# A Mamba-2 and mixture-of-experts layer on one core: three places in the order of the routing stage are changed

## The diff under test

Three calls are moved in the second stage. On VectorE `gated(0)` comes before `choose_weights(0)`. On TensorE `down(1)` comes before `turn_xn(8)`, and `up(4)` before `count(2)`. Nothing is added or left out.

```diff
--- before.py
+++ after.py
@@ -1903,8 +1903,8 @@
             normed(1)
             choose_groups(0)
             choose_experts(0)
+            gated(0)
             choose_weights(0)
-            gated(0)
             place_slots(0)
             gated(1)
             add_down(0)
@@ -2124,12 +2124,12 @@
             turn_xn(7)
             gate(2)
             logits(7)
+            down(1)
             turn_xn(8)
             add_parts(1)
             up(2)
             logits(8)
             turn_xn(9)
-            down(1)
             logits(9)
             turn_xn(10)
             count(1)
@@ -2144,8 +2144,8 @@
             gate(4)
             logits(12)
             turn_xn(13)
+            up(4)
             count(2)
-            up(4)
             logits(13)
             turn_xn(14)
             down(3)
```

## What the kernel has to compute

```python
x = x + mamba2(layernorm(x))      # (4, 512, 512) tokens; W_in, conv, SSD scan, gated RMS norm, W_out
x = x + ffn(layernorm(x))

def ffn(x):                        # 2048 tokens of 512; E = 32 experts, K = 4 of them for a token
    scores = sigmoid(x @ gate_w.T)
    sc = scores + gate_bias        # 4 groups of 8 experts; the 2 groups whose two best sum highest stay
    topk_idx = top_k(where(group kept, sc, 0), 4)
    topk_w = scores at topk_idx, divided by their sum, times 2
    buf[e, position of the token in e] = x            # at most CAP = 128 here for each expert
    ob = (silu(buf @ w1) * (buf @ w3)) @ w2
    shared = (silu(x @ shared_gate) * (x @ shared_up)) @ shared_down
    return sum_k topk_w[k] * ob[...] + shared
```

## Baseline

| | us |
|---|---|
| time, median of 3 (lowest, highest) | 1006.55 (1005.12, 1007.15) |
| the profiled execution's own time | 1005.0 |
| its span | 1003.2 |
| TensorE busy | 944.6 (94%) |
| VectorE busy | 726.0 (72%) |
| ScalarE busy | 580.0 (58%) |
| GpSimd busy | 372.5 (37%) |

### Profiler output for the unedited kernel

One profiled execution on the slowest core, in us unless ns is written; L12 is line 12 of the kernel. 1 busy time (PEld: TensorE's weight loads), 2 busy tenths in 40 slices (PEclk: granted clock), 3 DMA queues, 4 the chain that ended last, 5 costly groups with the idle time before them and its releaser, 6 DMA issues. The chain is left out here.

```text
span 1003.2 us, 21617 instructions
## 1 busy us (share of the span) xinstructions
PE 944.6 (94%) x8058; PEld 771.8 (77%) x8058; DVE 726.0 (72%) x1899; ACT 580.0 (58%) x1490; POOL 372.5 (37%) x270
## 2 busy tenths in 40 slices
PE   4988999999999999999999769989999999999995
PEld 4985887788779878877887438777778888888873
DVE  4899999999999999999998657876322222222597
ACT  0697889999999999898999911111012222222000
POOL 2144465336524543563267520766601111111000
PEclk9999999999999999999999979989999999999999
DMA  9645656574675567565847709724279999975796
GB/s 310 248 180 169 195 164 200 202 234 171 203 223 188 194 203 224 167 181 207 250 139 229 234 20 386 299 95 174 64 268 351 360 346 358 351 234 174 279 335 236
DMA packets 91699, 226.75 MB, mean 226 GB/s; under 512 B 12738, under 2 KB 29198, under 8 KB 81098
## 3 DMA queue, kind: packets, MB, share of 16 engines
q1 hardware_dynamic: 83056, 211.66, 62.9%
q0 software_dynamic: 7680, 13.31, 3.5%
q10 hardware_dynamic: 858, 0.40, 0.1%
HBM read 174.81 MB, written 62.65 MB: 237 GB/s over the span
## 5 line engine op out<-in xcount | busy, mean ns | idle before, releaser
L638 ACT ACTIVATE L<-L,cum_s 128x128 f32<-128x128 f32 x1024 | 310.4, 395 | 20.5 <-DMA L<-cum_rows 20.5
L1139 PE MATMUL bank<-xnT,win 128*128 128x131 f32 (+1 forms) x2304 | 279.9, 279 | 0.0
L1139 PEld LDWEIGHTS bank<-xnT,win 128*128 128x128 f32 x2304 | 268.2, 193 | 8.7 <-issue 8.7
L536 POOL TENSOR_TENSOR L<-L,cbm 128x2048 f32<-128x2048 f32 x32 | 145.8, 4558 | 3.9 <-ACT L L648 3.7
L1272 PE MATMUL bank<-wout,y 128*128 128x512 f32 x256 | 120.6, 616 | 7.4 <-DVE y L951 7.4
L648 ACT ACTIVATE L<-L 128x2048 f32<-128x2048 f32 x64 | 122.0, 1906 | 0.0
L799 DVE SCALAR_TENSOR_TENSOR cvx<-bank,hw,cvx 128x128 f32<-128x128 f32 x384 | 112.5, 345 | 4.5
L1958 DVE SCALAR_TENSOR_TENSOR tg<-tg,bank 128x256 f32<-128x256 f32 x32 | 13.5, 422 | 136.4 <-ACT tg L1731 136.4
L513 POOL TENSOR_TENSOR dx<-cvx,cols 128x1024 f32<-128x1024 f32 x16 | 33.8, 2110 | 190.0 <-DVE cvx L890 190.0
L1272 PEld LDWEIGHTS bank<-wout,y 128*128 128x128 f32 x256 | 48.7, 197 | 63.1 <-issue 53.7
L1653 POOL DMA_INDIRECT made_rows<-win,dest x32 | 31.2, 974 | 175.3 <-ACT win L1726 170.2
(11 more groups left out here) (255 smaller groups left out, 1527.4 us busy)
## 6 DMA issues: line engine op xcount, KB each, us to landing
L<-cum_rows SPq DMA_DIRECT2D x64, 1024.0 KB, 6.0
made_rows<-zeros SPq DMA_DIRECT2D x16, 1024.0 KB, 6.6
w1s<-in_L_ffn_w SPq DMA_DIRECT2D x32, 512.0 KB, 4.7
w3s<-in_L_ffn_w SPq DMA_DIRECT2D x32, 512.0 KB, 6.3
w2s<-in_L_ffn_w SPq DMA_DIRECT2D x32, 512.0 KB, 7.0
w1s<-made_rows SPq DMA_DIRECT2D x16, 1024.0 KB, 8.7
slot_rows<-zeros SPq DMA_DIRECT2D x16, 520.0 KB, 7.5
win<-slot_rows SPq DMA_DIRECT2D x32, 260.0 KB, 5.4
```

What stands on the lines that cost most here:

```text
L536: nc.gpsimd.tensor_tensor(piece, piece, cbm[:, n % 2:n % 2 + 1, :].to_broadcast([P, PH, P]), ALU.mult).then_inc(m_rd[q], 1)
L638: ins = nc.scalar.activation(row, row, ACT.Relu, scale=-1.0, bias=cum_s[:, n % 2, q * PH + h:q * PH + h + 1])
L1139: ins = nc.tensor.matmul(into[:, t * wide:(t + 1) * wide], win[:, k, c0 + t * P:c0 + (t + 1) * P], xnT[:, n % 2, k, HALO - halo:HALO + P], ...
```

## Measured

New time over old: 0.9947, so faster.

The kernel with the change takes 1002.18 us (median of 6, 1000.68 to 1004.13) beside 1007.56 us before (median of 6, 1005.12 to 1008.9): ratio 0.9947, 95% interval 0.9928 to 0.9966, so 3.4 to 7.3 us less. The profiled execution took 1003.4 us, above its median.

What follows compares the result with a forecast made beforehand. TensorE was taken to set the routing stage's pace, stopping for VectorE at three places. Gains of 3.26 + 2.54 + 0.5 = 6.3 us gave 1000.4 us, range 999.0 to 1003.2; faster by over 0.2% had chance 0.90.

Steps and rivals of the forecast that it cites:

- The forecast for this part: Third count: the fifth up product runs while VectorE finishes the third selection, removing a 3.26 us stop and 2.5 us slow clock.
- a clock fallen in the stop: Fifth up product behind the third count's stop: 6.28 us instead of 3.74, read as the half clock following a gap.
- The gain of the first two parts does not travel: Transpose 8 waits for normed(2), transpose 12 for normed(3): about 2 us reaches the second count, then is lost again.
- the 0.5: Transpose 12: about 0.5 us left of the first two parts' gain, since normed(3) waits for GpSimd until 660.31.
- All from there moved together: After the fifth up product: slots, scatters, fourth selection and experts all move together; later stages unchanged.
- The feared new gap: Before transpose 12: a new gap of about 1.5 us, the strongest way to the other side.
- the way to lose all: Half clock over gate(4) and up(4), 3.6 us each, giving 1007.5 us; milder, over half of one product, costs 1.7 us.
- The forecast's terms: Routing stage: 3.26 (stop before third count) + 2.54 (slow fifth up product) + 0.5 (left from first two parts) = 6.3 us.

## Afterwards

### Why the kernel became faster, and why the forecast held

In this part the stage is the routing stage, from TensorE's first transpose in it to the first expert product. Transpose 8 and transpose 12 are the first transposes of the third and the fourth batch, which wait for that batch's rows to be normed. The first two parts of the change are `gated(0)` moved on VectorE and `down(1)` moved on TensorE, the third is `up(4)`, the fifth up product.

**The main cause is one call moved on TensorE, the fifth up product set ahead of the third batch's count.** With it alone the stage took 135.48 us, with all three parts 135.47, before 141.94; the time fell by 5.0 us (ratio 0.9950) and 5.4 us (0.9947). TensorE had come to the count 3.26 us before VectorE had finished the selection that it reads, with a product behind it that did not need that count. The forecast for this part was 5.8 us, 3.26 for the stop and 2.54 for the slow product behind it; from transpose 12 to the first expert product the stage lost 6.06 us.

**Over two fifths of that are the clock, and it fell with the stop.** The forecast read the 6.28 us of the fifth up product, beside 3.74 for the same work elsewhere, as a clock fallen in the stop. The granted clock was 0.59 over this product before, and 1.00 after over it and the gate product ahead of it. Here are the kernel before and then the kernel after (columns: stretch, its length, busy time of TensorE, its weight loads, VectorE, ScalarE, GpSimd, granted clock, share of the DMA engines, GB/s):

```profile
669.90:676.30 6.40, 6.40 (x41) 6.28 (x42) 2.97 (x9) 0.00 (x0) 4.88 (x5) 0.59 0.35 99
```

```profile
663.00:671.00 8.00, 8.00 (x76) 7.68 (x76) 7.42 (x42) 1.79 (x3) 6.17 (x7) 1.00 0.32 114
```

0.59 is a mixture of its two levels, half and full (1.2 and 2.4 GHz). With the stop filled by 12 or 24 products that leave no result, and the count still waited for, the up product took 3.80 us both times; with 12 the stretch from transpose 12 on was 2.64 us shorter than before, though work had been added. In the two traces that keep the full stop the product took 6.28 and 5.26 us, in the five others 3.74 to 3.80. So about 2.6 of the 6.1 us are clock, and the rest is the stop.

**The gain of the first two parts does not travel, as forecast.** The argument was that the rows of the third and the fourth batch hang on VectorE and GpSimd work whose times these parts leave alone. About 2 us were to reach the second batch's count and to be lost again by transpose 12, but for 0.5. With the whole change that count came 2.03 us earlier (45.67 us into the stage, not 47.70), and transpose 12 came 0.41 us earlier. With the first two parts alone it came 60.92 us into the stage, before 60.96.

But the third part alone, which changes nothing ahead of transpose 12, shows 0.45 us there. So the 0.5 was right in size, but what the forecast gave as its source is not what brought it. In every kernel in which the up product behind transpose 8 took 3.82 us, and not 5.45, VectorE's wait of 0.44 us for it ahead of the second selection was gone. From transpose 8 to transpose 12 it is 25.44 us before and 24.93 to 24.98 with the whole change, with the third part alone and with the first two parts alone. Whether the moved `down(1)` has a share in that stays open. With it this product took 3.82 us in all three kernels, without it 3.82 us in one (the third part alone) and 5.45 to 5.79 in three.

**All from there moved together, as forecast.** GpSimd's scatters of the last two batches, the fourth selection and the first expert product all came earlier (the scatters of the last batch began 100.23 us into the stage instead of 106.58), and the experts took 183.43 us in all traces, to within 0.01 us. It is TensorE's own queue that brings the experts forward: behind the fourth count it never stops for more than 0.41 us in this stage, before and after, and the last scatter is issued 16 us ahead of the first expert product. The moved product ended 69.4 us into the stage; the forecast put its end at 69.7.

**The feared new gap did not come.** I had put about 1.5 us of idle time before transpose 12, and a half clock over both products behind it as the way to lose all. The idle time arose earlier, 2.06 us before the second count, since transposes and logits there had no down product between them any more; the gate product behind it took 5.30 us instead of 3.74. That filled the 1.5 us of the feared gap: TensorE came to transpose 12 just as its rows were ready (662.20, transpose at 662.29), and the two products behind ran in 3.74 us each. The slow clock was paid at a place where there was slack. No run shows why it fell there and not behind transpose 12, so in this the forecast had luck. With the third part alone a stop of 0.94 us did stand before transpose 12, and both products behind it still took 3.74 us.

**The time fell less than the stage.** The forecast's terms add up to 6.3 us and its 1000.4 us is 6.15 below the 1006.55 measured then; the stage gave 6.47 us, and the medians 5.4, with 3.4 to 7.3 as interval. The 1002.18 us lie 1.8 above the forecast and inside its range (999.0 to 1003.2); 1.0 of that is the time before, whose median of 6 is 1007.56. The code of the end is the same in all seven kernels that were traced (before, the whole change and five variants), and the end took 74.98 to 81.06 us: with the moved up product 81.06, 76.35 and 78.20, without it 77.74, 79.18, 74.98 and 79.74. No pattern with the change is seen in it. The last down product takes 3.70, 5.40 or 6.57 us there, and where it was slow a stop of over 3 us stood before it. The stop before it goes back to the DMA: VectorE makes this product's input behind a weighted sum of an earlier chunk, and there it waits for the experts' rows, 2.92 us before and 3.25 with the whole change, but 0.36 with 24 filler products. Here the kernel before, then the one with the filler:

```profile
984.04 0.75 DVE L1985 SCALAR_TENSOR_TENSOR w2s<-w1s,wk,w2s 128x512 f32<-128x512 f32 x1 [2.92 <-DMA w1s<-made_rows]
```

```profile
981.16 0.75 DVE L1985 SCALAR_TENSOR_TENSOR w2s<-w1s,wk,w2s 128x512 f32<-128x512 f32 x1 [0.36 <-DMA w1s<-made_rows]
```

The longer start (1.65 us) and the longer end (3.32) are why the profiled executions differ by only 1.5 us, though the stage is 6.47 shorter. That the end explains the last microsecond of the medians too is not shown.

**What stays open.** The first two parts alone measured 2.6 us less (0.6 to 4.6), of which their trace locates 0.93, and that is the fifth up product, which took 5.26 us there instead of 6.28 behind its stop. Taken with the third part they add nothing that the runs resolve (0.9947 with all, 0.9950 with the third alone, 0.9937 without the first), and the stage is the same to 0.01 us with them and without.

### What to carry to other kernels

When an engine waits in its queue for another's result, look for the next piece of work behind the wait that doesn't need it, and let it be at least as long as the stop; then add to the stop what the work behind it loses by the clock, as a price that may or may not be there. But follow each gain to the next wait of the same stage: two of these three moves took away a stop of 1.76 us, and alone they gained 0.04 us by transpose 12, because VectorE waited for GpSimd there (2.18 us). Where executions vary by some microseconds, count from a fixed instruction of the stage; a gain of 6 us in a span of 1000 that shows as 1.5 us between two profiles is then plain to see.

### What the runs showed of the hardware

The same stop isn't always followed by the low clock. A stop of 1.75 to 1.77 us before the first down product was followed by 5.37 us (before), 5.37 (third part alone) and 5.29 (24 filler products), but by 3.67 us in two others (first part undone, 12 filler products). A stop of 1.29 to 1.38 us before transpose 8 was followed by an up product of 5.45 us in two kernels and 3.82 in three. At the end stops of 0.69, 0.71, 1.70 and 3.43 us were followed by 3.70 us, but those of 3.17 and 3.75 by 5.40 and one of 3.84 by 6.57. After the stops of up to 1.13 us in the routing stage and at the end no product ran slow, and after 1.87 to 2.06 us before the second count it did in all three kernels (5.09 to 5.30 us). The stop of 2.56 to 2.65 us before the first transpose of the stage was followed by a slow product in all seven traces (4.77 to 5.37 us, where the next like it took 3.84). The Trainium skill, "TensorE: Matmul & The Clock Gate", section "What's actually happening", says that the chip's look at TensorE's activity is free-running and not started by the kernel, so that the point of change varies between runs; the 5.37 and 3.67 us after equal stops agree with that, and show no more than that.

A slow stretch ahead of a wait can cost nothing and a fast one can cost time, as one trace suggests. With 12 filler products the first down product ran fast, and TensorE waited 3.01 us instead of 1.32 before transpose 8. Over what stood behind the granted clock was 0.59 (636.3 to 644.6 us), and transpose 12 came 1.55 us later than before.
